# Reordering the first tiles of a fused graph layer and mixture of experts on one core: weight load in two, statistics and splits moved

## The edit

The graph weight is loaded as two halves with a semaphore each, and VectorE's statistics of a half wait for that half alone. `x_stats(0)` goes behind the mean's correction, `x_stats(1)` and `x_stats(2)` behind the variance. The first quarter of the weight is scaled by VectorE itself, so ScalarE scales three. `round_w(1)` goes ahead of `x_lo(0)`, and `round_x(2)` ahead of `x_stats(3)`. `hi_step` and `lo_step` come one tile later in each pair. TensorE takes tile 0 by quarters 0 and 1 together, then 2, then 3, and transposes tile 2 between the high and the low products of tile 1. Left out of the diff is only the removal of an import.

```diff
@@ -342,7 +341,7 @@
         tables_in = sem("tables_in")
         scalars_in = sem("scalars_in")
         small_in = sem("small_in")
-        gw_in = sem("gw_in")
+        gw_in = [sem(f"gw_in{h}") for h in range(2)]
         x_in = [sem(f"x_in{i}") for i in range(len(X_LOADS))]
         adj_in = [sem(f"adj_in{i}") for i in range(2)]
         dve_own = sem("dve_own")
@@ -504,7 +503,9 @@
         @block.sync
         def _(sp):
             sp.dma_start(sc[:, :], scalars).then_inc(scalars_in, 16)
-            sp.dma_start(gw_raw[:, :], gnn_w).then_inc(gw_in, 16)
+            for h in range(2):
+                at = slice(h * 2 * D, (h + 1) * 2 * D)
+                sp.dma_start(gw_raw[:, at], gnn_w[:, at]).then_inc(gw_in[h], 16)
             sp.dma_start(k_sb[:, 0:FIRST_CONSTS], consts[:, 0:FIRST_CONSTS]).then_inc(consts_in, 16)
 
             def load_x(i):
@@ -875,10 +876,9 @@
 
             scale_x(0)
             act.wait_ge(w_rstd, 1)
-            scale_w(0)
+            scale_w(1)
             scale_x(1)
             g_hi(0, 0)
-            scale_w(1)
             scale_w(2)
             scale_w(3)
             g_hi(1, 1)
@@ -891,7 +891,7 @@
                         g_hi(t + 2, t % 2)
                     if t + 4 < T:
                         scale_x(t + 4)
-                    if t == 2 * m:
+                    if t == 2 * m + 1:
                         hi_step(m % 2, 16 * (m // 2 + 1), None if m < 2 else m - 1)
             act.wait_ge(tables_in, 16)
 
@@ -1098,8 +1098,9 @@
             link(dve.tensor_scalar(rstd[:, :, 0], small[:, 16:17].to_broadcast([P, T]), 1.0, None, ALU.mult))
 
 
-            dve.wait_ge(gw_in, 16)
             for c in range(C):
+                if c % 2 == 0:
+                    dve.wait_ge(gw_in[c // 2], 16)
                 ins = dve.bn_stats(stats[:, c, :], gw_raw[:, c * D:(c + 1) * D])
             link(ins)
             dve.bn_aggr(small[:, 8:10], stats[:, :, :].rearrange("p a b -> p (a b)")).then_inc(w_means, 1)
@@ -1114,13 +1115,12 @@
                 dve.tensor_scalar(rstd[:, t, 1:2], mv[:, t, 0:1], small[:, 16:17], -1.0, ALU.mult, ALU.mult)
                 dve.tensor_scalar(x_pow[:, t:t + 1], mv[:, t, 1:2], LN_EPS, None, ALU.add).then_inc(x_var, 1)
 
-            x_stats(0)
             dve.wait_ge(w_sums, 1)
             link(dve.scalar_tensor_tensor(small[:, 11:12], side_bank(0)[:, 0:1], -1.0 / P, small[:, 8:9], ALU.mult, ALU.add))
             dve.scalar_tensor_tensor(small[:, 15:16], small[:, 11:12], small[:, 11:12], small[:, 9:10], ALU.mult, ALU.add
                                      ).then_inc(w_means, 1)
             dve.tensor_scalar(small[:, 21:22], side_bank(0)[:, 0:1], small[:, 17:18], -1.0 / P, ALU.mult, ALU.mult)
-            x_stats(1)
+            x_stats(0)
             dve.wait_ge(w_sums, 2)
             dve.tensor_scalar(small[:, 12:13], side_bank(1)[:, 0:1], D * D / (D * D - 1.0) / P, None,
                               ALU.mult).then_inc(w_var, 1)
@@ -1128,7 +1128,11 @@
             def round_w(c):
 
                 at = slice(c * D, (c + 1) * D)
-                dve.wait_ge(w_scaled, c + 1)
+                if c == 0:
+                    dve.wait_ge(w_rstd, 1)
+                    link(dve.tensor_scalar(gw_raw[:, at], gw_raw[:, at], small[:, 20:21], small[:, 21:22], ALU.mult, ALU.add))
+                else:
+                    dve.wait_ge(w_scaled, c)
                 link(dve.tensor_scalar(gw_raw[:, at], gw_raw[:, at], N_WGT, -N_WGT, ALU.min, ALU.max))
                 dve.tensor_scalar(w_int[:, at], gw_raw[:, at], MAGIC, MAGIC, ALU.add, ALU.subtract).then_inc(w_ready, 1)
 
@@ -1153,17 +1157,18 @@
                 dve.scalar_tensor_tensor(adj_lo[:, par, :], adj_raw[:, par, :], small[:, 0:1], adj_hi[:, par, :].bitcast(F32),
                                          ALU.mult, ALU.subtract).then_inc(adj_lo_ok, 1)
 
+            x_stats(1)
+            x_stats(2)
             round_x(0)
             round_w(0)
             round_x(1)
+            round_w(1)
             x_lo(0, 0)
-            x_stats(2)
-            round_w(1)
             round_w(2)
             round_w(3)
             x_lo(1, 1)
+            round_x(2)
             x_stats(3)
-            round_x(2)
             x_stats(4)
             round_x(3)
             x_stats(5)
@@ -1555,11 +1560,15 @@
                     ins = pe.transpose(side_bank(par)[:, c * P:(c + 1) * P], xq[:, par, c * P:(c + 1) * P], ident)
                 ins.then_inc(xq_t, 1)
 
-            def support(t, par):
+            def support(t, par, between=None):
                 both = ((xq_hi, xq_hi_ok), (xq_lo, xq_lo_ok))
                 if t >= 2:
                     pe.wait_ge(relu_ok, t - 1)
-                for c, (part, made) in product(range(C), both) if t == 0 else ((c, h) for h in both for c in range(C)):
+                by_half = [(c, h) for h in both for c in range(C)]
+                by_quarter = [(c, h) for at in ((0, 1), (2,), (3,)) for h in both for c in at]
+                for c, (part, made) in by_quarter if t == 0 else by_half:
+                    if c == 0 and part is xq_lo and between is not None:
+                        transpose_x(between, between % 2)
                     if c == 0:
                         pe.wait_ge(made, t + 1)
                     if t == 0:
@@ -1600,8 +1609,8 @@
             pe.sem_inc(adj_mm, 1)
             def pair(m, par):
                 for t in (2 * m, 2 * m + 1):
-                    support(t, t % 2)
-                    if t + 2 < T:
+                    support(t, t % 2, between=2 if t == 1 else None)
+                    if 0 < t < T - 2:
                         transpose_x(t + 2, t % 2)
                 if m >= 1:
                     pe.wait_ge(sup_ok, m * 2)
```

More of the change, by code:

```diff
@@ L16 @@
 from contextlib import ExitStack
-from itertools import product
 import numpy as np
```

## The computation

```python
# x: 2048 x 512, adj: 2048 x 2048, graph weight: 512 x 512
w_q  = round(clip((w - mean(w)) / std(w) / wgt_alpha, -1, 1) * 7)
x_q  = round(min(layernorm(x) / act_alpha, 1) * 15)
sup  = round(min(relu(x_q @ w_q * deltas) / act_alpha2, 1) * 15)
x    = x + (adj / s) @ sup * s * act_alpha2 / 15
z    = layernorm(x)
e1, e2, p1, p2 = two best of 16 experts by softmax(z @ Wr + br), weights normalised
x    = x + sum_i p_i * (gelu(layernorm(z @ W1[e_i] + b1) * g1 + be1) @ W2[e_i] + b2)
```

## Baseline

| What | Value |
|---|---|
| median of three runs | 493.76 us |
| the profiled execution's own time, and its span | 493.86 us, 492.1 us |
| TensorE matmul busy | 454.0 us (92%) |
| VectorE busy | 350.0 us (71%) |
| ScalarE busy | 306.0 us (62%) |
| GpSimd busy | 228.2 us (46%) |
| TensorE's shares of 40 slices (12.3 us each), the first four | 0, 7, 8, 9 tenths |
| DMA moved | 91.30 MB, mean 186 GB/s |

### Its profile

How to read it: one execution, slowest core, us unless ns; L and a number is a source line. 1 busy time by engine, 2 the same in 40 slices (tenths; PEclk the granted TensorE clock), 3 DMA queues, 4 the chain that set the end, 5 groups by cost and what they waited for, 6 DMA issues and landing times.

```text
span 492.1 us, 10312 instructions
## 1 busy us (share of the span) xinstructions
PE 454.0 (92%) x2260; PEld 373.2 (76%) x2261; DVE 350.0 (71%) x735; ACT 306.0 (62%) x511; POOL 228.2 (46%) x267
## 2 busy tenths in 40 slices
PE   0789999999999999989999999999899998999990
PEld 0568888877888888868777888888787776888870
DVE  5898864786788877876757686677896775767730
ACT  1667462474544334346878778779886975897550
POOL 4363330342155627553455655454535636455542
PEclk9999999999999999899999999999999999999997
DMA  8621224885645644249969787966889788675543
GB/s 303 266 79 51 87 65 172 297 313 171 227 156 178 206 137 130 85 116 276 282 173 257 210 246 199 252 134 206 258 239 302 234 218 259 164 193 87 87 67 43
DMA packets 33532, 91.30 MB, mean 186 GB/s; under 512 B 6160, under 2 KB 6304, under 8 KB 32992
## 3 DMA queue, kind: packets, MB, share of 16 engines
q1 hardware_dynamic: 19664, 60.60, 37.6%
q0 software_dynamic: 9232, 21.98, 21.0%
q10 hardware_dynamic: 4608, 8.39, 4.6%
HBM read 71.89 MB, written 19.07 MB: 185 GB/s over the span
## 4 chain that ended last, share of the span: by engine, by line
PE 60%; DMA 14%; DVE 8%; issue 6%; ACT 3%; DVEq 2%; POOL 2%; SPq 1%; POOLq 1%; ACTq 1%
PE ps L1595 18%; PE ps L1854 7%; PE ps L1858 7%; PE ps L1850 7%; PE ps L1579 6%; DMA w_raw<-in_w 6%; DMA out<-y_sb,scat_i 5%; PE ps L1567 5%; PE ps L1635 2%; PE ps L1760 2%; PE ps L1874 2%; DVE w_split L1460 1%; PE ps L1626 1%; DMA gw_raw<-in_gnn_w 1%; PE ps L1555 1%
## 5 line engine op out<-in xcount | busy, mean ns | idle before, releaser
L776 POOL DMA_INDIRECT out<-y_sb,scat_i x35 | 63.0, 1799 | 43.2 <-DMA out<-y_sb,scat_i 25.7
L1460 DVE TENSOR_TENSOR w_split<-w_raw,w_split x56 | 67.2, 1221 | 11.1 <-issue 10.4
L747 POOL DMA_INDIRECT xg<-xn_rows,tok_i x39 | 45.4, 1164 | 46.4 <-ACT gate L972 31.7
L1021 ACT ACTIVATE g_sb<-ps,be_sb,g_sb 128x128 f32<-128x128 f32 x152 | 56.9, 455 | 15.8 <-PE ps L1874 15.6
L832 ACT ACTIVATE adj_hi<-adj_raw,small 128x1024 fp32r<-128x1024 f32 x32 | 36.8, 1150 | 40.6 <-PE ps L1595 34.5
L1007 ACT ACTIVATE w_split<-w_raw x28 | 53.0, 1912 | 5.9 <-DMA w_raw<-in_w 4.9
L1153 DVE SCALAR_TENSOR_TENSOR adj_lo<-adj_raw,small,adj_hi 128x1024 fp32r<-128x1024 f32 x32 | 40.8, 1276 | 19.7 <-ACT adj_hi L832 19.6
L1483 DVE TENSOR_SCALAR h_hat<-ps,h_mv,h_rs 128x512 f32<-128x512 f32 x38 | 30.7, 809 | 26.2 <-POOL h_rs L758 26.1
L1595 PE MATMUL ps<-sup,adj_lo 128*128 128x512 f32 x192 | 49.2, 398 | 0.0
L1595 PE MATMUL ps<-sup,adj_hi 128*128 128x512 f32 x192 | 49.2, 398 | 0.0
L1850 PE MATMUL ps<-w_split,gt_hi 128*128 x152 | 44.5, 414 | 0.7 <-ACT gt_hi L1026 0.7
(11 more groups left out here) (220 smaller groups left out, 952.6 us busy)
## 6 DMA issues: line engine op xcount, KB each, us to landing
w_raw<-in_w SPq DMA_DIRECT2D x64, 512.0 KB
adj_raw<-in_adj_steps SPq DMA_DIRECT2D x32, 512.0 KB, 3.5
out<-x_sb ACTq DMA_DIRECT2D x16, 256.0 KB, 2.8
xn_rows<-xn ACTq DMA_DIRECT2D x16, 256.0 KB, 2.8
bias_rows<-in_b SPq DMA_DIRECT2D x16, 256.0 KB
x_sb<-in_x SPq DMA_DIRECT2D x3, 1024.0 KB, 12.3
gw_raw<-in_gnn_w SPq DMA_DIRECT2D x1, 1024.0 KB, 4.9
x_sb<-in_x SPq DMA_DIRECT2D x2, 512.0 KB, 6.7
```

What stands on the lines that cost most here:

```text
L747: return pool.indirect_dma_start(to, None, xn_rows, bass.IndirectOffsetOnAxis(ap=tok_i[:, s:s + 1], axis=0)).then_inc(landed[s % 2], 16)
L776: pool.indirect_dma_start(out, bass.IndirectOffsetOnAxis(ap=at, axis=0), y_sb[:, par, :], None, compute_op=ALU.add).then_inc(scattered[par ...
L1021: ins = act.activation(g_sb[:, par, c * P:(c + 1) * P], ht_ps(par)[:, c * P:(c + 1) * P], ACT.Gelu, scale=g1_sb[:, bass.ds(e * C + c, 1)], ...
L1460: return dve.tensor_tensor(w_parts(n, 1, e + 1, 2 * h, 2), w_raw[:, n, :, :].rearrange("p a n -> p (a n)")[:, at], w_parts(n, 0, e + 1, 2 ...
```

## On the chip

The kernel needs nearly the same time, 0.47% less.

The changed kernel takes 491.23 us (median of 17 runs, 489.33 to 496.12), the kernel before 493.89 us (17 runs, 490.64 to 495.56). The ratio is 0.9953 with a 95% interval of 0.9933 to 0.9974: 0.9953 x 493.89 is 2.3 us less, with 1.3 to 3.3 us in the interval. The profiled execution took 490.04 us, with a span of 488.3 us. One execution of either kernel differs from the next by several microseconds, so the front is read from the traces and not from single times.

The account below looks back on a forecast made before the run. TensorE was taken to bound the kernel from about 31 us, VectorE's queue the front before it; 0.6 + 1.1 + 1.28 less about 0.3 gave 2.7 us, of which 2.6 off 493.76 us: 491.2 us, range 489.8 to 493.6 us.

Parts of the forecast that it names:

- the move: VectorE's queue: the adjacency's low part (1.28 us at 26.32 us) goes behind tile 3's low part, counted as 1.28 us.
- VectorE's queue sets the pace of the whole front: TensorE's first 31 us: VectorE's low part of tile 3 releases the low products that the first adjacency step follows.
- TensorE has no slack after the front: From about 31 us on: TensorE bounds the kernel, so nearly all of the sooner first adjacency step reaches the experts.
- The weight's statistics: VectorE's front: half runs while the second half arrives, about 1.2 us sooner; 0.6 us let through because of GpSimd.
- The reordering of the first tiles: VectorE's front: tile 2's statistics move into a wait; with the scaled quarter and earlier transposes, about 1.1 us net.
- what now stands ahead of tile 0's rounding: VectorE's front: statistics that now come before tile 0's rounding, a loss of about 0.3 us.
- that quarter: The weight's quarter that VectorE scales itself, counted within the gain of about 1.1 us net.
- Earlier transposes of tile 2: TensorE's front: tile 2's transposes, at 21.56 us after 0.73 us idle, come sooner, within the 1.1 us net.
- four terms: The front's sum: 0.6 + 1.1 + 1.28, less about 0.3, giving 2.7 us.
- The feared side: After the front: the later adjacency split delays buffers and next loads; gain lost with 1 us more, 494.8 us.

## Looking back

### Why the forecast of 491.2 us held, and which of its steps did not

**The cause.** TensorE waited 1.42 us for the low part of tile 3, which stood in VectorE's queue behind the low part of the first adjacency block (1.28 us), work that nothing needed yet. With only the adjacency split moved a tile later, in the kernel before, that wait fell to 0.23 us, the first adjacency step came 1.20 us sooner, counted from the weight's statistics, and the kernel took 492.15 us against 493.65 us (ratio 0.9964, interval 0.994 to 0.9987). With everything of the change but that move it took 493.39 us, ratio 1.0, and the step came 0.27 us sooner. So the move is four fifths of the 1.49 us that the change wins between the weight's statistics and the first adjacency step. The forecast had put 1.28 us on it, the length of that work: right. That VectorE's queue sets the pace of the whole front, as it also said, was too wide: in the kernel before, the chain that ended last ran from 11.77 to 15.21 us through GpSimd and ScalarE.

**That it reaches the end.** The forecast said that TensorE has no slack after the front. It had the first adjacency step near 28.5 us; the step starts at 29.57 us, 1.6 us sooner than before. These 1.6 us stand unchanged from the first adjacency step (31.18 to 29.57 us) to the last adjacency products (197.1 to 195.5 us), and with eight more passes over the weight put into the front of the changed kernel, the step came 5.29 us later and the time rose by 5.1 us (about 3.5 to 6.7 us by the intervals). Right, and shown at a size well over the spread; shown for a delay, that is, and for a gain by the 1.2 us of the moved split.

**The weight's statistics.** The forecast let 0.6 us of 1.2 us through, because half of the statistics would run while the second half arrives. The first half landed only 0.3 us ahead of where the whole had landed (VectorE started at 5.91 us instead of 6.20 us), the second at 7.24 us, 1.1 us after the whole. The aggregate of the statistics began at 8.59 us instead of 8.71 us; over the seven kernels that were traced it began at 8.82 us on average with halves and at 8.88 us with one load (without the eight extra passes that one kernel had). The term is about 0.1 us in place of 0.6 us, less than the 0.9 us by which these starts differ among themselves. The forecast took the end of the transfer as fixed and divided it; in fact splitting it moved its end (6.10 to 6.52 us in the three traces with one load, 7.12 to about 8.0 us in the four with halves). The Trainium skill, DMA: Bandwidth & Descriptors, in the section Bandwidth, gives the rule to "Batch DMAs to ≥1 MiB for ≥75% of peak", measured on loads that GpSimd issues. The loads here are SyncE's, and the trace goes the same way: the 1 MB load landed 4.87 us after its issue, the two halves 6.01 us after the first of them was issued (1.23 to 7.24 us). How much of that is their size and how much the other loads in flight is not separated.

**The reordering of the first tiles.** The forecast had 1.1 us for it, less 0.3 us. Measured from the weight's statistics to the first adjacency step, all of it together brought 0.27 to 0.29 us. What the traces show of the reason is in the stretch up to the statistics of tile 3, whose inverse deviation the scaling of tile 3 waits for; no run tested its pieces one by one with a clear answer. Windows of the kernel before (length, then busy us of PE, PEld, DVE, ACT and POOL):

```profile
8.71:20.04 11.33, 6.36 (x19) 4.56 (x20) 9.14 (x30) 6.33 (x9) 3.92 (x8) 1.00 1.02 412
```

and of the changed kernel:

```profile
8.59:19.75 11.16, 6.12 (x19) 4.91 (x20) 9.88 (x32) 5.52 (x8) 4.42 (x8) 1.00 1.03 416
```

VectorE works 9.88 us of 11.16 where it worked 9.14 of 11.33. The change did fill its waits (1.3 us for the first scaled quarter is gone), but with work of its own: scaling that quarter (0.54 us) and rounding tile 2 (0.42 us) now stand ahead of tile 3's statistics, and putting tile 0's statistics behind the mean's correction opened a new wait of 0.7 us. Of 2.2 us of waits 1.3 us are left, and the work grew by 0.7 us. The forecast named that quarter as a gain only, and had no price for what entered the stretch.

There is a second price beside it, and the chain of the changed kernel goes through it. GpSimd does tile 0's inverse deviation before it takes up the weight's. Tile 0's statistics now come later, so GpSimd starts on tile 0 at 11.42 us instead of 10.20 us. The weight's variance, ready at 11.33 us (before 11.69 us), has to wait for it until 12.40 us. The weight's scale is ready 13.32 - 8.59 = 4.73 us after the aggregate's start, before 12.96 - 8.71 = 4.25 us: 0.5 us later, and tile 0's transposes start at 13.97 us instead of 12.59 us. The forecast had 0.3 us for what now stands ahead of tile 0's rounding, and no price for GpSimd's later start. When tile 1 is scaled, at 15.38 us, VectorE has itself been done for only 0.1 us, so the two prices lie side by side and do not add up.

Earlier transposes of tile 2, the last part of the term, are worth nothing. In the changed kernel they start at 21.77 us instead of 21.56 us. With the weight in one load again they start 21.37 - 8.82 = 12.55 us after the aggregate's start, where the changed kernel has 21.77 - 8.59 = 13.18 us, and the first adjacency step follows the aggregate by the same 21.0 us.

**Why the total fits all the same.** The forecast took 2.6 us off; the front gives 1.5 to 1.6 us; the timed difference is 2.3 us with 1.3 to 3.3 us in its interval. Both numbers lie in it, so the hit on 491.23 us owes something to chance: of four terms one held, and 1.4 us of the sum of 2.7 us shrank to 0.3 to 0.4 us. In the two profiled executions 1.2 us more come from TensorE's clock, which as far as seven traces can tell goes with no part of the change (below). Another 1.1 us come from the experts' loop, 245.2 us long before and 244.1 us after. In the four traces of the whole change (three of them with one further edit) it took 244.1 to 244.6 us, in the three others 245.2 to 246.2 us. That could be the part of the timed 2.3 us that the front does not explain, but no run shows what would cause it, and it stays open.

**The feared side.** The forecast feared that a later split would hold up buffers and the loads behind them, for 1 us more. It did not: between 31 and 90 us TensorE is busy without a gap in both kernels. The one late adjacency load of the seven traces (1.3 us of waiting near 96 us) came with the split at its old place. The waits of TensorE for the low parts, in the list of its waits in the kernel before (us in total, times, longest):

```profile
PE ps L1567 <- DVE xq_lo L1141: 1.7, 2, 1.4
```

and in the changed kernel:

```profile
PE ps L1576 <- DVE xq_lo L1145: 0.5, 2, 0.3
```

### What to carry to other kernels

Where one engine feeds another from a queue in program order, look at the last wait of the engine that sets the end, and see what stands directly ahead of its releaser in that queue: work that nobody needs yet is a candidate to go behind it. Here that cost nothing that the traces show, and 1.28 us moved were 1.20 us won. Filling gaps with other early work wins only gap minus new work (here 0.3 us of a hoped 0.8 us), so count both, on every engine of the chain, up to the instruction that the next chain starts from. Issuing a transfer in halves can move its end: here the last half landed 1.1 us after the whole had.

### What the runs showed of the hardware

TensorE's granted clock fell to half, 1.2 instead of 2.4 GHz, for about 3.4 us between 205.7 and 209.1 us in the kernel before, after sixteen small matmuls of the router and a wait of only 0.25 us, and that execution lost 1.2 us by it: from the first gathered rows to the experts' loop it took 223.05 - 205.75 = 17.3 us, where the changed kernel took 220.24 - 204.15 = 16.1 us with the same wait and a full clock. The split moved alone and the changed kernel with one load had the dip too; the kernels with the split put back, with the front 5 us later and with tile 0's statistics ahead did not. From the last start of the adjacency products to the experts' loop it is 25.9 or 26.0 us in the three traces with the dip and 24.7 us in the four without. As far as seven traces can tell it goes with no part of the change. The Trainium skill, TensorE: Matmul & The Clock Gate, in the section What's actually happening, has 1.2 and 2.4 GHz as the two states of the clock that one sees; the trace agrees (windows of 1 us wholly inside the dip show 0.50, those wholly outside 1.00).

VectorE began on the weight's second half at 7.14 us in the kernel with the split put back, at 7.26 us in the changed kernel and only at 8.07 us in the one with tile 0's statistics ahead, whose loads are all the same: the landing of the first loads alone moves the front by up to 0.9 us from one execution to the next.
